# A windowed-attention block in fp32: two small projections on row tiles of the array, one PSUM bank for scores, and other orders on four engines

**Profile.** How to read it: one execution, slowest core, us unless ns; L and a number is a source line. 1 busy time by engine, 2 the same in 40 slices (tenths; PEclk the granted TensorE clock), 3 DMA queues, 4 the chain that set the end, 5 groups by cost and what they waited for, 6 DMA issues and landing times.

```text
span 10395.9 us, 476982 instructions
## 1 busy us (share of the span) xinstructions
PE 9644.4 (93%) x186368; PEld 7742.2 (74%) x186368; DVE 8578.1 (83%) x28705; ACT 7590.2 (73%) x14330; POOL 4840.3 (47%) x4115
## 2 busy tenths in 40 slices
PE   8999999999999999999999999999999999999998
PEld 6777777777777777777777777777777777777776
DVE  7888888888888888888888888888888888888887
ACT  6777777777777777777777777777777777777776
POOL 4444444444444444444444444444444444444444
PEclk9999999999999999999999999999999999999999
DMA  5666666666666666666666666666666666666666
GB/s 143 169 169 169 169 169 170 168 166 169 169 169 168 170 169 168 168 169 170 170 170 169 169 170 168 168 169 167 169 169 169 170 168 168 168 169 168 169 168 157
DMA packets 4215498, 1744.98 MB, mean 168 GB/s; under 512 B 3403680, under 2 KB 4149792, under 8 KB 4215456
## 3 DMA queue, kind: packets, MB, share of 16 engines
q1 hardware_dynamic: 3003040, 1442.28, 55.1%
q10 hardware_dynamic: 1212416, 302.12, 13.4%
HBM read 894.12 MB, written 660.60 MB: 150 GB/s over the span
## 4 chain that ended last, share of the span: by engine, by line
DVE 41%; PE 34%; ACT 12%; issue 12%; DVEq 0%; ACTq 0%; DMA 0%; SPq 0%; POOL 0%; POOLq 0%
DVE vd L593 14%; PE ps L726 8%; PE ps L739 6%; ACT qbd L384 6%; PE ps L686 5%; PE ps L701 5%; PE ps L676 4%; DVE prob L569 4%; DVE xn L556 4%; DVE top L564 4%; ACT L404 3%; DVE total L576 3%; PE ps L714 3%; DVE xres L608 3%; DVE gn_st L529 3%
## 5 line engine op out<-in xcount | busy, mean ns | idle before, releaser
L331 POOL TENSOR_TENSOR gn_rstd<-gn_var,minus_half 128x4 f32<-128x4 f32 x1024 | 1034.3, 1010 | 4167.5 <-DVE gn_var L548 4167.5
L726 PEld LDWEIGHTS ps<-turned,vd 128*64 128x64 f32 x65536 | 2080.7, 138 | 596.6 <-ACT turned L410 519.3
L593 DVE TENSOR_SCALAR vd<-vc,cst 128x512 f32<-128x512 f32 x4096 | 2367.7, 638 | 0.1
L726 PE MATMUL ps<-turned,vd 128*64 128x36 f32 x65536 | 2287.9, 227 | 3.7 <-ACT turned L410 3.7
L410 ACT ACTIVATE turned<-ps 64x288 f32<-64x288 f32 x4096 | 1729.5, 422 | 181.8 <-PE ps L714 135.1
L564 DVE TENSOR_REDUCE top<-ps 128x64 f32<-128x576 f32 x1024 | 770.3, 752 | 1154.0 <-PE ps L701 1153.9
L339 POOL TENSOR_TENSOR wgt<-prob,total 128x288 f32<-128x288 f32 x2048 | 1427.6, 719 | 423.9 <-DVE total L579 423.9
L357 POOL TENSOR_TENSOR xres<-xres,b_row 81x1024 f32<-81x1024 f32 x512 | 1208.8, 2361 | 817.6 <-DMA xres<-in_x 817.6
L686 PE MATMUL ps<-wv_s,xn 128*90 128x128 f32 x8192 | 1097.5, 277 | 221.7 <-DVE xres L608 221.4
L714 PE MATMUL ps<-cst,wgt 128*128 128x128 f32 x8192 | 1299.2, 280 | 0.0
L393 ACT ACTIVATE vnat<-ps 90x512 f32<-90x512 f32 x1024 | 606.8, 593 | 930.6 <-PE ps L686 915.9
(11 more groups left out here) (68 smaller groups left out, 14211.5 us busy)
## 6 DMA issues: line engine op xcount, KB each, us to landing
o_scr<-att ACTq DMA_DIRECT2D x2048, 144.0 KB, 3.7
canvas<-o_scr SPq DMA_DIRECT2D x512, 576.0 KB, 5.7
vc<-v_scr SPq DMA_DIRECT2D x4096, 60.0 KB, 2.2
v_scr<-vnat SPq DMA_DIRECT2D x1024, 180.0 KB, 3.4
kmask<-knat SPq DMA_DIRECT2D x4096, 45.0 KB, 4.3
xin<-in_x SPq DMA_DIRECT2D x512, 320.0 KB, 3.3
xres<-in_x SPq DMA_DIRECT2D x512, 320.0 KB
out_y<-xres SPq DMA_DIRECT2D x512, 320.0 KB, 3.1
```

What stands on the lines that cost most here:

```text
L593: ins = nc.vector.tensor_scalar(view(vd[j], 0, P, h * HD, (8 * C, 4), (C, 8), (1, HD)), view(vc[q], 0, P, j * 8 * HD, (IMGS * HD, 4), (HD, ...
L726: ins = nc.tensor.matmul(ps[64 * e:64 * e + 64, to:to + 36], vd[r // 2][:, at:at + C], view(turned[r], 0, P, ((k * 4 + a) * 2 + e) * 18, ( ...
```

**Starting point.**

| | before |
|---|---|
| median of 3 runs | 10412.34 us (10390.59 to 10421.0) |
| profiled execution, time / span | 10397.7 us / 10395.9 us |
| TensorE matmul busy | 9644.4 us (93%) |
| VectorE busy | 8578.1 us (83%) |
| ScalarE busy | 7590.2 us (73%) |
| GpSimd busy | 4840.3 us (47%) |
| chain that ended last | DVE 41%, PE 34%, ACT 12%, issue 12% |
| DMA | mean 168 GB/s, 0.5 to 0.6 of the queue engines' time |
| granted TensorE clock | 0.997 of full |

**Reference program.**

```python
qkv  = einsum('bhwc,oc->bhwo', gn(x), w_qkv)            # 3 x 64 outputs
q, k, v = heads_of_windows(qkv)                         # 16 windows x 9 pixels, 4 heads x 16
attn = softmax(einsum('bhwid,bhwjd->bhwij', q, k) * 16 ** -0.5 + bias)
out  = einsum('bhwij,bhwjd->bhwid', attn, v)
canvas = zeros(b, 9, 9, 64).at[windows].add(reordered(out))
h1 = einsum('bhwc,oc->bhwo', canvas, w1) + b1           # 32 outputs
h1 = gelu(layer_norm(h1) * ln_g + ln_b)
return x + einsum('bhwc,oc->bhwo', h1, w2) + b2         # 64 outputs
```

**Patch.** v's projection and the second linear map become twice as many matmuls, each on 64 of the 128 rows (one tile per image of a pair, or per half of the hidden channels) and with half the columns, the two tiles writing two banks; the zero blocks in the weights go. The second bank comes from the scores, whose two halves now share one. Images within a half are numbered accordingly. The lists of SP, POOL, ACT and DVE are reordered.

```diff
-        XT, QK, VY, SC, TB, OB, HB = 0, BANK, 2 * BANK, (3 * BANK, 4 * BANK), 5 * BANK, 6 * BANK, 7 * BANK
+        XT, QK, VY, SC, TB, OB, HB = 0, BANK, 2 * BANK, 4 * BANK, 5 * BANK, 6 * BANK, 7 * BANK
...
 # SP, iteration
                 if runs(i, par, LAG_SCORE):
                     get_v(i, par)
+                if runs(i, par, LAG_HID):
+                    load_res(i, par, LAG_HID)
+                if runs(i, par, LAG_PROJ):
+                    put_v(i, par, 0)
                 if runs(i, par, -1):
                     load_x(i, par, -1)
-                if runs(i, par, LAG_PROJ):
-                    put_v(i, par, 0)
-                if runs(i, par, LAG_HID):
-                    load_res(i, par, LAG_HID)
...
 # POOL, iteration
-                if runs(i, par, LAG_SCORE):
-                    weigh(i, par, 0)
                 if runs(i, par, LAG_HID):
                     pixel_rstd(i, par)
+                if runs(i, par, LAG_SCORE):
+                    weigh(i, par, 0)
...
 # ACT, copy_v and iteration
-                nc.scalar.activation(view(vnat[j], 0, GP, 0, (HD, 8), (8 * HD, HEADS), (1, HD)),
-                                     view(ps, 0, GP, VY, (C, 8), (HD, HEADS), (1, HD)), ACT.Copy).then_inc(v_copied[j], 1)
+                nc.scalar.activation(view(vnat[j], 0, GP, 0, (4 * HD, 2), (8 * HD, HEADS), (1, 4 * HD)),
+                                     view(ps, 0, GP, VY, (BANK, 2), (C, HEADS), (1, 4 * HD)), ACT.Copy).then_inc(v_copied[j], 1)
...
-                if runs(i, par, LAG_SCORE):
-                    exponential(i, par, 0)
                 if runs(i, par, LAG_AV):
                     copy_av(i, par, LAG_AV, 0)
                 if runs(i, par, LAG_PROJ):
                     copy_q(i, par, 0)
                 if runs(i, par, LAG_AV):
                     copy_w(i, par, 1)
+                if runs(i, par, LAG_SCORE):
+                    exponential(i, par, 0)
...
 # DVE, iteration
-                if runs(i, par, LAG_AV):
-                    widen_v(i, par, LAG_AV, 1)
                 if runs(i, par, LAG_SCORE):
                     shift(i, par, 0)
                 if runs(i, par, 0):
                     group_stats(i, par, 0)
                     group_var(i, par, 0)
-                if runs(i, par, LAG_SCORE):
-                    invert(i, par, 0)
-                if runs(i, par, 0):
-                    normalise(i, par, 0)
                 if runs(i, par, LAG_OUT):
                     add_y(i, par, 0)
                 if runs(i, par, LAG_HID):
                     pixel_var(i, par)
+                if runs(i, par, 0):
+                    normalise(i, par, 0)
+                if runs(i, par, LAG_SCORE):
+                    invert(i, par, 0)
+                if runs(i, par, LAG_AV):
+                    widen_v(i, par, LAG_AV, 1)
                 if runs(i, par, LAG_SCORE):
                     shift(i, par, 1)
                 if runs(i, par, 0):
                     group_stats(i, par, 1)
-                if runs(i, par, LAG_SCORE):
-                    widen_v(i, par, LAG_SCORE, 0)
-                if runs(i, par, 0):
                     group_var(i, par, 1)
                 if runs(i, par, LAG_SCORE):
                     invert(i, par, 1)
                 if runs(i, par, 0):
                     normalise(i, par, 1)
+                if runs(i, par, LAG_OUT):
+                    add_y(i, par, 1)
                 if runs(i, par, LAG_HID):
                     scale_hid(i, par)
-                if runs(i, par, LAG_OUT):
-                    add_y(i, par, 1)
+                if runs(i, par, LAG_SCORE):
+                    widen_v(i, par, LAG_SCORE, 0)
...
 # PE, project_v, scores, output
-                    ins = nc.tensor.matmul(ps[0:GP, VY + k * P:VY + (k + 1) * P], xn[1 - par][:, at:at + GP], wv_s[:, :],
-                                           start=True, stop=True)
+                    for e in range(2):
+                        ins = nc.tensor.matmul(view(ps, 0, GP, VY + e * BANK + k * HD, (C, HEADS), (1, HD)),
+                                               xn[1 - par][e * C:(e + 1) * C, at:at + GP], wv_s[e * C:(e + 1) * C, :],
+                                               start=True, stop=True)
...
-                after(pe, shifted[j], steps(i, par, LAG_SCORE, 1))
+                after(pe, shifted[1 - j], steps(i, par, LAG_SCORE, 1 - j))
...
-                    at = (2 * u + m) * PX
-                    ins = nc.tensor.matmul(ps[0:PX, VY + m * 4 * C:VY + (m + 1) * 4 * C], act_hid[:, at:at + PX], w2_s[:, :],
-                                           start=True, stop=True)
+                    at = (2 * m + u) * PX
+                    for e in range(2):
+                        ins = nc.tensor.matmul(view(ps, 0, PX, VY + e * BANK + m * C, (2 * C, 2), (1, C)),
+                                               act_hid[64 * e:64 * e + 64, at:at + PX], w2_s[64 * e:64 * e + 64, :],
+                                               start=True, stop=True)
```

More of the change, by code:

```diff
@@ L89, in build_windowed_attention @@
         wk_s = sb("wk_s", P)
-        wv_s = sb("wv_s", P)
+        wv_s = sb("wv_s", C)
         cst = sb("cst", consts.shape[1])
@@ L112, in build_windowed_attention @@
         lnb = sb("lnb", 1)
-        w2_s = sb("w2_s", 4 * C)
+        w2_s = sb("w2_s", 2 * C)
         b2_row = sb("b2_row", C)
         ps = ctx.enter_context(nc.psum_tensor("ps", [P, 8 * BANK], fp32))
-        XT, QK, VY, SC, TB, OB, HB = 0, BANK, 2 * BANK, (3 * BANK, 4 * BANK), 5 * BANK, 6 * BANK, 7 * BANK
+        XT, QK, VY, SC, TB, OB, HB = 0, BANK, 2 * BANK, 4 * BANK, 5 * BANK, 6 * BANK, 7 * BANK
         GN_AT, VAR_AT = XT + HCOLS, HB + HCOLS
@@ L361, in iteration @@
                     group_rstd(i, par, 0)
+                if runs(i, par, LAG_HID):
+                    pixel_rstd(i, par)
                 if runs(i, par, LAG_SCORE):
                     weigh(i, par, 0)
-                if runs(i, par, LAG_HID):
-                    pixel_rstd(i, par)
                 if runs(i, par, LAG_HID):
@@ L563, in shift @@
                 dve.wait_ge(scored[j], steps(i, par, LAG_SCORE))
-                nc.vector.tensor_reduce(view(top[j], 0, P, 0, (2, 32), (1, 2)), view(ps, 0, P, SC[j], *windows), AX.XY,
+                nc.vector.tensor_reduce(view(top[j], 0, P, 0, (2, 32), (1, 2)), view(ps, 0, P, SC, *windows), AX.XY,
                                         ALU.max).then_inc(maxed[j], 1)
@@ L569, in shift @@
                     ins = nc.vector.tensor_tensor(view(prob[j], 0, P, w * NT, (18, 32), (3, 3), (1, 3)),
-                                                  view(ps, 0, P, SC[j] + 2 * w, (UNIT, 32), (5, 3), (1, 3)),
+                                                  view(ps, 0, P, SC + 2 * w, (UNIT, 32), (5, 3), (1, 3)),
                                                   view(top[j], 0, P, w, (2, 32), (0, 3), (0, 3)), ALU.subtract)
@@ L606, in add_y @@
                 dve.wait_ge(biased, steps(i, par, LAG_OUT))
-                xr = view(xres[q], 0, PX, u * C, (2 * C, 2), (4 * C, 4), (1, C))
-                nc.vector.tensor_tensor(xr, view(ps, 0, PX, VY, (4 * C, 2), (C, 4), (1, C)), xr,
+                xr = view(xres[q], 0, PX, u * 2 * C, (C, 2), (4 * C, 4), (1, C))
+                nc.vector.tensor_tensor(xr, view(ps, 0, PX, VY, (BANK, 2), (C, 4), (1, C)), xr,
                                         ALU.add).then_inc(y_added[u], 1)
             def iteration(i, par):
-                if runs(i, par, LAG_AV):
-                    widen_v(i, par, LAG_AV, 1)
                 if runs(i, par, LAG_SCORE):
@@ L691, in scores @@
                 q = (par - LAG_SCORE) % 2
-                after(pe, shifted[j], steps(i, par, LAG_SCORE, 1))
-                nc.tensor.matmul(ps[:, SC[j]:SC[j] + SCOLS], one_hot[0:96, :],
+                after(pe, shifted[1 - j], steps(i, par, LAG_SCORE, 1 - j))
+                nc.tensor.matmul(ps[:, SC:SC + SCOLS], one_hot[0:96, :],
                                  view(bias_parts, 0, 96, 0, (0, 32), (1, UNIT)), start=True, stop=False)
@@ L699, in scores @@
                             at = (k * 8 + g * 4 + a) * 30
-                            to = SC[j] + (k * 2 + g) * 60
+                            to = SC + (k * 2 + g) * 60
                             ins = nc.tensor.matmul(ps[32 * a:32 * a + 32, to:to + 60], qbd[j][:, at:at + 32],
@@ L724, in attend @@
                             to = OB + (k * 4 + a) * 36
-                            at = (a * 8 + r % 2 * 4 + 2 * k + e) * C
+                            at = (a * 8 + e * 4 + r % 2 * 2 + k) * C
                             ins = nc.tensor.matmul(
@@ L740, in hidden @@
                             view(ps, 64 * s, 64, HB + ki * 9 + kj, (PX, 4), (18, 4), (2, 4)), w1_bd[:, :],
-                            view(canvas, 0, P, n * NWIN + s * 32, (64, 2), (1, 32)), start=False, stop=n == NT - 1)
+                            canvas[:, n * NWIN + s * 64:n * NWIN + (s + 1) * 64], start=False, stop=n == NT - 1)
```

(14 more changed lines are left out.)

**Outcome.** Change in run time: +18.0%.

The changed kernel takes 12281.49 us (median of 4 runs, 12277.56 to 12283.19) against 10410.31 us: a ratio of 1.180, interval 1.178 to 1.182. It is slower by 3.65 us a step (24.0 us instead of 20.3), far outside the range of the forecast.

The account below looks back on a forecast made before the run. No single engine was taken to bound the kernel, but a chain of waits through TensorE, VectorE and ScalarE. A new loop of 17.4 us plus the spread gave 9780 to 10600 us; predicted 10000 us, range 9450 to 10750.

Parts of the forecast that it names:

- the collision: VectorE's spread of v beside GpSimd's bias addition: 3.33 us instead of 1.66, making the step 20.7 us (10600 us), not 19.1.
- a new loop: Chain from q's copy through exponential, reciprocal, spread, k's projection, attention and back to q: about 17.4 us plus the spread.
- the strongest way to end slower: Spread behind the reciprocals, held up by GpSimd's weighing and bias addition: 20.8 us or more a step, 10650; slower given 0.36.
- the price of the spread: Time of the spread for the second half on VectorE: 1.66 us by itself, 3.33 us beside GpSimd's bias addition.
- the lower half: Leaning between a step of 19.1 us without a collision (9780 us) and 20.7 us with one (10600 us): 10000 us.
- tiles that run side by side: v's projection and second linear map on TensorE: about 2.1 us a step saved if two row tiles overlap, otherwise nothing.

**Why the prediction was wrong.**

**The main cause.** The change moved one item of VectorE's list, the spread of v for half 1, to the moment when GpSimd weighs the softmax and adds b2. The spread took 4.63 us there, where the other spread of the step, with GpSimd at rest, took 1.67. Attention on TensorE waited 3.46 us for it, and TensorE's clock fell to about half for the 6 us behind the wait. With GpSimd made to wait until the spread had ended, and nothing else changed, the kernel took 9884.75 us instead of 12281.49.

**Where the 3.65 us a step come from.** Against that kernel without the collision (19.3 us a step) the changed one loses 4.7 us a step. 3.0 of them (11428.84 less 9884.75 us, over 512 steps) are the longer spread on the loop, measured with TensorE's wait filled with matmuls that nobody reads, so that the clock stayed full; 1.7 (12281.49 less 11428.84) are the clock. What else the change does is worth 1.0 us a step in the good direction, from 20.3 to 19.3, and 1.6 when the spread is put back to its old place (9611.43 us).

**What held.** The forecast named a new loop through ScalarE, VectorE and TensorE and put it at 17.4 us plus the spread. The chain of the kernel in which GpSimd waits shows that loop, 19.1 us with a spread of 1.57. With the wait filled, a step was 22.3 us with a spread of 4.58. It also named the collision as the strongest way to end slower.

**The step that failed: the price of the spread.** The forecast took 1.66 us for the spread without a collision and 3.33 with one, and leaned to the lower half. The 3.33 was a spread that had met only the rest of one bias addition. Of its four pieces the first was held up until that addition ended, and the others ran at their usual speed (shortest, median and longest piece in ns):

```profile
L593 DVE TENSOR_SCALAR vd<-vc,cst x4: 473/475/2145, 5005.1 to 5008.0; 128x512 f32<-128x512 f32 x4
```

In the new place the two instructions of the weighing and the whole addition lie beside it, 1.56 and 2.52 us one behind the other, and each of the three held up one piece: the first piece took 387 ns, the next two 964 on average, the last 2557. So the spread lasted 0.3 us ahead of the weighing, 4.0 us with both, and 0.3 us behind the addition. The sum should have been 17.4 + 4.6, 22.0 us a step or 11300 us, above the top of the range, 10750. Even with what the weighing and the addition took in the kernel before (1.40 and 2.35 us) it is 21.7 us a step, some 11100 us. That they would meet the forecast had said itself, when it named the strongest way to end slower; it put that meeting at 20.8 us or more a step, the price of the rest of one addition again. The Trainium skill, page "GPSIMD Engine Reference", section "Key points", says that GpSimd shares its SBUF interfaces with VectorE and contends with VectorE instructions that run in a two-port mode or have two SBUF inputs. The trace agrees: four pieces between SBUF tiles took 1.67 us alone and 4.63 us beside GpSimd. Whether these pieces run in such a mode, no trace here shows.

**The term that was missing: the clock.** The forecast took TensorE's durations as fixed, since the kernel before ran at 0.997. A wait of 3.46 us ended that: over the next 5.95 us the granted clock was 0.55, attention took 1.93 us for 1.06 and q's projection 1.50 for 0.80. Three wide matmuls inside the wait, 2.84 us of work with no use, brought the clock to 0.999 and the time down by 853 us. The Trainium skill, page "TensorE: Matmul & The Clock Gate", section "HAM oscillation — how this bites in real kernels", tells of a loop that waits between groups of matmuls and starts every group at the low clock; the granted clock here agrees, 0.55 behind the wait and 1.00 in the rest of the step.

**The row tiles.** The forecast hoped for 2.1 us a step from tiles that run side by side. At full clock, in the chains of waits, v's projection of one half of the images went from 1.08 to 0.79 us and the second map of one half from 0.93 to 0.60, 1.2 us a step over both halves. With the old lists they made the kernel slower, 10672.19 us (ratio 1.025), while the granted clock fell to 0.940; a step that ran at full clock throughout took 20.2 us, one with a third at half clock 22.0. That the clock is the whole of this loss is argued from the trace and not shown by a run. In the changed kernel the tiles were not the cause: the new lists without them took 11937.18 us.

**What to carry to other kernels.**

Before moving a VectorE item that works between SBUF tiles, write down what GpSimd does at its new place, and price the meeting as a queue: here every GpSimd instruction that the spread met held up one of its pieces until 0.3 us behind its own end. The size of the item does not protect it. In the kernel in which GpSimd waits, a tiny operation on two SBUF inputs, usually 0.16 us, met the bias addition and ended with it:

```profile
6008.80 0.64 DVE L548 TENSOR_TENSOR gn_dev<-gn_dev 128x4 f32<-128x4 f32 x1
```

Not every such item is held up: the aggregation of the group statistics, from SBUF to SBUF, took 0.18 and 0.28 us beside the same addition, as it did alone. VectorE items that read PSUM were not held up either: finding and subtracting the second half's score maxima took 0.75 and 0.82 us beside the weighing, the group statistics 0.68 beside the addition, as they did alone. Those are the neighbours to choose. And where TensorE gets less work but no shorter waits, price the clock as well: the same matmuls took 1.7 to 1.9 times as long behind the wait here.

**What the runs showed of the hardware that was not expected.**

TensorE's clock fell behind short waits too, though not behind all of them: with row tiles and the old lists the wait right ahead of one half-clock stretch was 0.90 us, and the next 7.1 us ran at 0.52, while waits of 0.93 us at the same place one step earlier and one step later were followed by full clock. The kernel before, with a wait of 0.79 us there, stayed at 0.997. What decides it no run here shows.

A program a little longer can be fetched again in every pass of its loop. With 24 matmuls and their weight loads added to a step the instruction queue moved 37.54 MB instead of 0.51, and TensorE stopped for 3.81 us between passes of the loop; with six it moved 0.51 MB. A probe made of many small instructions measured this and not what it was made for.
